# First cross attention's beginning: the fourth pair of rows is normalised and turned inside the first slot, and TensorE multiplies the identity in its first waits

### What does this kernel compute?

```python
def _L0_xattn_ref(x, latents, ln_m_g, ln_m_b, ln_l_g, ln_l_b, Wq, Wkv, Wout):
    x = layer_norm(x, ln_m_g, ln_m_b)            # context rows, 32 x 256 x 256
    lat = layer_norm(latents, ln_l_g, ln_l_b)    # 32 x 64 x 256
    q = lat @ Wq
    kv = jnp.concatenate([x, lat], axis=1) @ Wkv
    k, v = jnp.split(kv, 2, axis=-1)
    ...
    attn = jax.nn.softmax(jnp.einsum('bhid,bhjd->bhij', q, k) * scale, axis=-1)
    out = jnp.einsum('bhij,bhjd->bhid', attn, v)
    return out @ Wout
x = x + _L0_xattn_ref(ctx_1024, _layernorm(x), ...)
```

### What does the change do?

The third argument of each `fill` names a PSUM buffer that is written with identity times identity and not read. On TensorE 24 such matmuls stand ahead of the first transposes, 4 ahead of the first query projection, 9 ahead of the first scores, and 7 take the place of the turning of pair 3, which moves into slot 0 behind `begin_qk(1)`; the wait for its remainder ahead of `begin_qk(1)` goes. VectorE takes the remainder of pair 2, and normalises pair 3, inside slot 0 behind the remainder of `e_T`, and takes pair 3's remainder behind that of `qk`. ScalarE's stores of pairs 2 and 3 go into slot 0 as well. GpSimd takes the remainder of the latent rows ahead of pair 3's standard deviation.

```diff
 # TensorE, slot
-                        pe.wait_ge(hat_lo, 4 * j + FIRST + t // 2)
+                        if not (begins and m == 0):
+                            pe.wait_ge(hat_lo, 4 * j + FIRST + t // 2)
...
+                    if begins and m == 0:
+                        turn_first(3)
+                        pe.wait_ge(hat_lo, 6)
                     weigh_rows(n, m)
 # TensorE, ahead of slot 0
+                fill(nc, k, s_ps[:, 0, :], 24)
                 pe.wait_ge(lat_ready, 2)
...
                 turn_first(0)
+                fill(nc, k, s_ps[:, 0, :], 4)
                 project_q(0, 0)
                 turn_first(1)
                 begin_qk(0, 0)
+                fill(nc, k, s_ps[:, 0, :], 9)
                 scores(0, 0)
                 turn_first(2)
-                turn_first(3)
+                fill(nc, k, yo_ps, 7)
                 pe.wait_ge(hat_lo, 4)
 # ScalarE, slot
+                    if begins and m == 0:
+                        first_rows(2)
                     exponent(n + 1, 0)
                     exponent(n + 1, 1)
                     if m % 2 == 0:
                         store_qk(U + 1)
+                        if begins and m == 0:
+                            first_turned(3)
+                            first_rows(3)
 # ScalarE, ahead of slot 0
                 first_turned(2)
-                first_turned(3)
-                for i in range(1, 4):
-                    first_rows(i)
+                first_rows(1)
 # VectorE, slot
                     rest_of_e_T(n, 0)
                     rest_of_e_T(n, 1)
+                    if begins and m == 0:
+                        first_pair_lo(2)
+                        held_n = step.n
+                        first_pair_norm(3)
+                        once.append(step.n - held_n)
                     maximum(n + 1, 0)
...
                             rest_of_o(BODY * LOOP // 2 * gg + m // 2 - 1)
+                        if begins and m == 0:
+                            first_pair_lo(3)
 # VectorE, ahead of slot 0
                 normalise(0, 1)
-                first_pair_norm(3)
-                first_pair_lo(2)
-                first_pair_lo(3)
                 tile_stats(FIRST, 0)
 # GpSimd, ahead of slot 0
                 split_wq(1)
-                first_rstd_of(3)
-                pool.wait_ge(first_rstd_ready, 4)
+                pool.wait_ge(wq_ready, 2)
                 pool.wait_ge(lat_rows_hi, 2)
                 remainder(nc.gpsimd, lat_rows[S:P, 0, :, :], p_twice[S:P, :, :], lat_rows[S:P, 0, :, :]).then_inc(lat_rows_lo, 2)
                 pool.wait_ge(lat_rows_lo, 2)
+                first_rstd_of(3)
+                pool.wait_ge(first_rstd_ready, 4)
                 first_rows_lo(1)
```

More of the change, by code:

```diff
@@ L735, in _ @@
                 normalise(0, 1)
-                first_pair_norm(3)
-                first_pair_lo(2)
-                first_pair_lo(3)
                 tile_stats(FIRST, 0)
+                once = []
                 before = step.n
@@ L742, in _ @@
                     slot(0, m)
-                per = step.n - before
+                per = step.n - before - once[0]
+                before += once[0]
                 with dve.Fori(1, STEPS // (BODY * LOOP)) as gg:
```

### What did one profiled run look like?

The page is one execution under the profiler, slowest core; times in us unless marked ns, Lnnn a source line. Parts: engine busy times, 40 slices in busy tenths (PEclk is TensorE's granted clock), DMA queues, the critical chain, the costliest instruction groups (busy, mean ns, idle before and its releaser), DMA issues. The chain is left out here.

```text
span 1847.4 us, 38223 instructions
## 1 busy us (share of the span) xinstructions
PE 1732.9 (94%) x13127; PEld 1512.8 (82%) x13128; DVE 1309.5 (71%) x3319; ACT 849.0 (46%) x1977; POOL 547.1 (30%) x618
## 2 busy tenths in 40 slices
PE   4999999999999999998999988999999899889997
PEld 4999999999999999998777777889655655588997
DVE  6888888888888888888577536765444588862332
ACT  3666666666666656665434234533232333312322
POOL 4111111111111111111144455555211455412332
PEclk8999999999999999999999989999999999989999
DMA  6121111212122211211000000000651400091110
GB/s 205 58 64 61 58 53 55 63 57 60 48 61 64 61 52 52 64 56 39 12 1 1 24 12 12 14 22 0 203 182 34 177 1 0 0 298 48 50 51 27
DMA packets 84716, 110.86 MB, mean 60 GB/s; under 512 B 10204, under 2 KB 62471, under 8 KB 84425
## 3 DMA queue, kind: packets, MB, share of 16 engines
q1 hardware_dynamic: 80890, 99.84, 17.3%
q0 software_dynamic: 2944, 8.13, 1.5%
q10 hardware_dynamic: 720, 0.79, 0.1%
HBM read 97.72 MB, written 7.21 MB: 57 GB/s over the span
## 5 line engine op out<-in xcount | busy, mean ns | idle before, releaser
L109 POOL TENSOR_SCALAR x_rstd<-x_mv 128x1 f32<-128x1 f32 (+1 forms) x71 | 19.2, 270 | 657.5 <-DVE x_mv L85 657.4
L494 ACT ACTIVATE x_e<-x_s_ps,x_neg_max 128x320 f32<-128x320 f32 x258 | 135.4, 527 | 130.0 <-DVE x_neg_max L604 128.4
L486 ACT CAST x_e_T_hi<-x_e_T_ps 128x384 fp32r<-128x384 f32 x256 | 110.4, 483 | 179.1 <-PE x_e_T_ps L333 179.1
L131 POOL TENSOR_TENSOR s_view<-s_view,s_view 128x512 fp32r<-128x512 f32 (+2 forms) x76 | 143.2, 1894 | 151.2 <-ACT s_view L1631 86.7
L345 PE MATMUL x_s_ps<-x_xn_T_hi,x_qk_hi 128*128 128x320 f32 x516 | 172.4, 334 | 7.6 <-DVE x_qk_lo L131 7.5
L123 PE MATMUL s_bank<-s_view,s_view 128*128 128x256 f32 (+1 forms) x488 | 160.6, 329 | 4.4 <-DVEq L1970 3.0
L345 PE MATMUL x_s_ps<-x_xn_T_hi,x_qk_lo 128*128 128x320 f32 x516 | 161.0, 312 | 0.0
L345 PE MATMUL x_s_ps<-x_xn_T_lo,x_qk_hi 128*128 128x320 f32 x516 | 160.8, 312 | 0.0
L126 PE MATMUL s_bank<-s_view,s_view 128*128 128x256 f32 (+1 forms) x488 | 155.6, 319 | 2.7 <-POOL s_view L131 2.7
L124 PE MATMUL s_bank<-s_view,s_view 128*128 128x256 f32 (+1 forms) x488 | 155.9, 320 | 0.0
L131 DVE TENSOR_TENSOR x_e_T_lo<-x_e_T_ps,x_e_T_hi 128x384 fp32r<-128x384 f32 x256 | 129.6, 548 | 22.9 <-ACT x_e_T_hi L486 22.9
(11 more groups left out here) (452 smaller groups left out, 4822.8 us busy)
## 6 DMA issues: line engine op xcount, KB each, us to landing
m_w<-L_ffn_W SPq DMA_DIRECT2D x16, 1024.0 KB, 11.6
x_wq_raw<-w SPq DMA_DIRECT2D x34, 256.0 KB, 3.5
x_wo<-w SPq DMA_DIRECT2D x33, 256.0 KB, 2.6
x_raw<-ctx SPq DMA_DIRECT2D x66, 128.0 KB, 2.1
x_wv<-w SPq DMA_DIRECT2D x32, 256.0 KB, 3.1
x_wk<-w SPq DMA_DIRECT2D x32, 256.0 KB, 2.8
x_keys_T<-ctx_T SPq DMA_DIRECT2D x4, 2048.0 KB, 9.2
x_rows<-ctx SPq DMA_DIRECT2D x4, 2048.0 KB, 14.9
```

Of the source, the lines that this page charges most:

```text
L131: return eng.tensor_tensor(lo, x, hi.bitcast(F32), ALU.subtract)
L486: nc.scalar.copy(e_T[0][:, :, h, :], e_T_ps[:, h, 0:3 * P].rearrange("p (c n) -> p c n", c=3)).then_inc(e_T_hi, 1)
L494: nc.scalar.activation(e[:, h, :], s_ps[:, h, 0:ALLK], ACT.Exp, bias=neg_max[:, h:h + 1], accum_out=total[:, h:h + 1]).then_inc(exp_ready, 1)
```

### How long did it take before?

| | |
|---|---|
| time, median of 3 runs | 1844.72 us (1841.98 to 1848.18) |
| the profiled execution: its time, its span | 1849.22 us, 1847.4 us |
| TensorE matmul busy (PE) | 1732.9 us, 94% of the span |
| VectorE busy (DVE) | 1309.5 us, 71% |
| ScalarE busy (ACT) | 849.0 us, 46% |
| GpSimd busy (POOL) | 547.1 us, 30% |
| mean granted clock of TensorE | 0.982 |

### Did it help?

Run time stayed within half a per cent, up by 0.18%.

| | before | after |
|---|---|---|
| time, median of 20 runs | 1845.76 us (1841.98 to 1849.75) | 1849.38 us (1844.72 to 1853.43) |
| ratio after to before | | 1.0018, 95% interval 1.0011 to 1.0025 |
| the profiled execution: its time, its span | 1849.22 us, 1847.4 us | 1848.86 us, 1847.0 us |
| TensorE busy | 1732.9 us | 1745.7 us |

A forecast was written before the change was run, and what follows sets the result against it. TensorE was taken to bound the steady part, VectorE the beginning. Gains of 2.1 us (collision) and about 1.5 us (waits), less about 1.5 us, were summed to 2 us earlier: 1842.7 us, range 1838.5 to 1847.5 us.

The forecast's parts named there:

- it can only shift when the steady part begins: Steady part: TensorE, 50.00 us busy in 50 us, sets the time; the change can't touch that, only its beginning.
- 2 us earlier into the steady part: Beginning of the kernel: the sum of gains and losses there, put at 0.1% of the time.
- the waits: Beginning: VectorE's own waits for ScalarE and for slow matmuls, about 1.5 us gained.
- kept all of its work on the path: Slot 0: 1.8 us of normalising and 1.5 us of remainders stay on VectorE's path to the scores at 47.22 us.
- a collision at about 27.7 us: Beginning: GpSimd's moved latent remainder meets pair 2's second normalising half and may hold the first maxima 1 to 2 us.
- 2.1 us gained and 1.5 us lost: Beginning: 2.1 us from ending pair 3's collision with GpSimd, about 1.5 us lost at the earlier place.
- Fills may keep the clock at its upper level there: At 37 to 40 us, granted clock 0.50 before: fills may hold TensorE's clock up; no separate size given.
- The rival named for the slower side: Beginning: GpSimd remainder and fills hold VectorE's first softmax, slot 0 waits stay; 3 us later; over 0.3% slower: chance 0.04.

### Why was the prediction wrong?

It forecast 1842.7 us, 2 us less than the time before as it then stood, in a range of 1838.5 to 1847.5 us. Measured were 1849.38 us against 1845.76 us: 3.6 us slower, outside the range.

- **The main cause.** The step that failed is "it can only shift when the steady part begins", which put the cost of the change behind its beginning at nothing. The 44 matmuls on the identity are 176 more instruction records of TensorE ahead of the loop of the first cross attention, and with the loop at that place TensorE pauses twice instead of once each time the loop turns back: a second pause of 1.57 and of 1.48 us in the two turns, and a lower clock behind it (matmuls of 320 columns take 0.47 us instead of 0.31). The two bodies of the loop together take 420.84 us instead of 414.07, 6.77 us more. Ten matmuls more on the identity, which move the loop a little further, removed the second pause: 413.45 us for the two bodies and 1843.78 us for the kernel. The old order of work with 44 such matmuls at its start had the second pause: 420.64 us for the two bodies and 1851.29 us for the kernel.
- **What the pause is.** It is a wait for instructions, as far as the rows show: no semaphore is waited for, and one more 16 KB block of instructions is transferred in each body (18 and 17 instead of 17 and 16). The same counts, 18 and 17, stand in the old order with 44 identity matmuls, and 17 and 16 in the three kernels without a second pause that were made from the kernel after. The transfers' times fit too. In all six kernels (before, after and the four variants) one block starts 2.5 to 3.1 us ahead of the first matmul behind the turn and the next one 0.5 to 1.1 us behind it. At the first turn of the kernel after this next block lands at 446.95 us; TensorE, idle since 446.71, goes on at 448.28 us, 1.33 us later. Each of the four second pauses ends 1.3 to 1.4 us behind such a landing, and each of the twelve first ones 1.5 to 1.7 us. The Trainium skill, "Runtime: NRT & Kernel Launch", section "Instruction fetch mechanics", says that instructions are refilled in blocks of 16 KiB, 256 instructions, and that a taken branch breaks the sequential prefetch. The traces agree: the records on q8 are 16 KB each, and the first pause of 1.3 to 2.0 us stands at the turn in all six kernels. That the second pause is the boundary to the next block, a few instructions behind the loop's first, is the reading that fits the runs with 0, 20, 44 and 54 identity matmuls in the new order (pause only with 44) and with 0 and 44 in the old (only with 44). The addresses themselves were not read.
- **The gain at the beginning was right in kind, too small in size.** "2 us earlier into the steady part" measured 3.55 us at the first scores of slot 1 (43.67 us instead of 47.22), and 3.56 us at the first turn of the loop. The term that was mis-sized is the waits, put at 1.5 us. Between 12 us and the first scores of slot 1 VectorE, which sets the pace there, was idle for 4.04 us after the change and 6.84 us before it, 2.8 us less; TensorE's own wait for the fourth pair fell from 5.76 to 1.29 us. The other 0.75 us is less busy time of VectorE ahead of these scores: the forecast kept all of its work on the path, but the remainder of the fourth pair (0.76 us) now runs behind the low part of qk, from 43.44 us.
- **The collision was moved and not removed.** From 25 us to the first scores of slot 1, slowed VectorE operations lost 3.48 us after the change (1.91, 2.85 and 1.36 us where 0.88 us is undisturbed), and 3.34 us before it (1.26 and 2.96 us against 0.88, and 1.27 us for a softmax product that takes 0.39). The forecast had the new place right, a collision at about 27.7 us that holds the first maxima by 1 to 2 us: they came at 30.42 us instead of 29.13. But it had 2.1 us gained and 1.5 us lost here, a gain of 0.6 us that isn't there. The Trainium skill, "SBUF — State Buffer", section "SBUF: two separate sides", describes a port pair that VectorE and GpSimd share: a VectorE operation with two SBUF inputs and a GpSimd operation that reads SBUF lock each other out, and the first has the pair for the whole instruction. The rows agree: GpSimd's 2.35 us from 27.46 us and VectorE's 2.85 us from 27.65 us overlap, and VectorE ends 0.7 us behind it.
- **"Fills may keep the clock at its upper level there" was right and worth next to nothing in the new order.** Fills are the matmuls on the identity, and "there" is 37 to 40 us: the granted clock was 1.00 in it instead of 0.50, and 0.81 with the new order alone. The sixteen matmuls into qk ran in 1.16 us instead of 1.93, and the low part of qk was started at 24.56 us instead of 25.90. But VectorE's next operation then took 1.91 us beside GpSimd's remainder of the query weights, where 0.88 us is undisturbed, and the first scores of slot 1 came at 43.67 us with the matmuls on the identity and at 43.84 us without. In the old order 44 such matmuls brought 2.35 us there (44.87 us instead of 47.22).
- **The rival named for the slower side**, a first softmax held by GpSimd and the identity matmuls with the waits of slot 0 left as they were, did not happen: slot 1 starts earlier. That its 1848 us lies near the measured 1849.38 us is chance.

Beneath it, the new order of work is a small gain: alone, without any matmul on the identity, the kernel took 1843.75 us, a ratio of 0.9987 (0.9974 to 0.9999) to before. Of its 3.4 us at slot 1 the medians show 1.5 us and the ratio 2.4 us, with an interval from 0.2 to 4.8 us. The interval holds the whole 3.4 us, so no loss in later stages is shown, and none is ruled out.

### What carries over to other kernels?

Instructions added ahead of a loop move the loop among the blocks in which instructions arrive; here that cost 6.8 us in two turns, twice what the change gained. When a loop turns back in a stage that TensorE bounds, look at the waits for "issue" behind each turn, and time the change with a few instructions more or less before judging it: ten matmuls whose result nobody reads made the difference between 1849.38 and 1843.78 us. And a collision of VectorE with GpSimd swallowed most of what was gained just ahead of it here (a start 0.98 us earlier became an end 0.26 us earlier). Moving it to where VectorE would wait anyway is the next thing to try; no run here did.

### What did the runs show of the hardware?

- A second pause of 1.48 to 1.58 us with no semaphore waited for, six transposes and four matmuls behind a loop's turn, and the clock at its lower level behind it. A body of 1833 matmuls took 206.0 to 207.9 us without it (eight bodies in four kernels) and 210.2 to 210.7 us with it (four bodies in two kernels).
- All sixteen pauses at the turns ended 1.3 to 1.7 us after a 16 KB transfer on the instruction queue q8 had landed.
- The clock follows the idle time. Over the 10 us from each turn the mean granted clock was 0.66 at all four turns with a second pause. At the eight turns with one pause it was 1.00 six times and 0.83 twice, where that one pause was 1.82 and 1.89 us long; a pause of 1.86 us left it at 1.00.
- One matmul of float32 identities, 128 x 128, is two matmul and two weight load records: 24 of them are 48 matmul records in 7.39 us. A filler costs twice the instructions that it seems to, by the records.
